# A graph network's prelude: written scatters in two lists, and a static degree walk

### What does this kernel compute?

```python
msgs = h[src]
agg = jax.ops.segment_sum(msgs, dst, num_segments=N)                       # stages 0 to 4: plain sums
deg = jax.ops.segment_sum(jnp.ones((src.shape[0],), h.dtype), dst, num_segments=N)
agg = agg / jnp.maximum(deg, 1.0)[:, None]
...
deg = jax.ops.segment_sum(edge_attr, dst, num_segments=N)                  # stages 5 to 13: weighted
w = dinv[src] * edge_attr * dinv[dst]
for l in range(NUM_LAYERS):
    for k in range(1, K + 1):
        x = jax.ops.segment_sum(w[:, None] * x[src], dst, num_segments=N)
        out = out + x @ W[l, k]
```

### What was edited?

The scatters write instead of adding. For that, `summed` first adds up on VectorE the edges that fall on one element: a lane is compared with itself moved by 1 to 40 places, and each edge takes the values of the equal ones. The count lanes are loaded from the inputs, not from the padded copy, and are two lists of 364 and 300 scatters; the second fills the dense groups from the sixth on, and stage 0 waits for it only there. Within a list a scatter waits for the landing of the one issued three before it (seven before it, for the weights and in the kernel before). Stages 0 to 4 gather 12 tiles, not 10. Stage 0 begins its edges at beat 90 of its 164. The degree walk has a fixed order, and each step is one product with two columns (ones and weights); it and the tables that it needs run beside the scatters. The scatters of the weights go into stages 1 to 4, and a gather waits until the sweep is near (`pace`). What only the general path needs has moved into that path.

```diff
-ZQ = 4
+ZQ = 2
+NEAR = 40
-EARLY = Split([4, 4, 2], [4] * 9 + [3], 160)
-LATE = Split([4, 4, 4, 4, 2], [4] * 7 + [3], 296)
-SPLITS = [EARLY] * 5 + [LATE] * 9
+FIRST = Split([4, 4, 4], [4] * 9 + [1], 90)
+EARLY = Split([4, 4, 4], [4] * 9 + [1])
+LATE = Split([4, 4, 4, 4, 2], [4] * 7 + [3])
+SPLITS = [FIRST] + [EARLY] * 4 + [LATE] * 9
+CUT = 5
+LISTS = [Lanes(192, 556, 4, 0, EARLY.ns * P, (EARLY.ns + 4 * CUT) * P),
+         Lanes(532, CHUNKS, 4, 4, (EARLY.ns + 4 * CUT) * P, N),
+         Lanes(296, CHUNKS, QS, 0, LATE.ns * P, N)]
...
+def pace(a, c):
+    p, (pair, slot) = SPLITS[a], divmod(c, CHP)
+    first = slot if slot < MIX else MIX + 2 * (slot - MIX) if slot < MIX + 3 else slot + 3
+    m = p.beat_of((pair * STP + first) // HB) * p.mm // p.beats
+    k, m = divmod(m, 4 * TILES)
+    ends = itertools.accumulate(o[3] * p.dense[k] for o in FROM[a].order)
+    return k * FROM[a].ng + sum(e <= m for e in ends) - AHEAD_UNITS
...
             # sync, fast path: the loads of the sweep
                     for k, w in enumerate(SPLITS[a].dense):
+                        for q in range(4):
+                            if a == 0 and k == 0:
+                                sp.wait_ge(scattered[q], LISTS[0].lap * 16)
+                            if a == 0 and k == CUT:
+                                sp.wait_ge(scattered[4 + q], LISTS[1].lap * 16)
...
             def scatter(which, i):
-                r, q = divmod(i, QS)
+                r, q = divmod(i, p.laps)
...
-                if done:
-                    pool.wait_ge(scattered[q], done * 16)
-                    pool.wait_ge(scattered[(q + 1) % QS], (done + (q == QS - 1)) * 16)
+                if r or which == 2:
+                    pool.wait_ge(scattered[p.first_lap + q], landings(q) * 16)
+                    pool.wait_ge(scattered[p.first_lap + (q + 1) % p.laps], (landings((q + 1) % p.laps) + (q == p.laps - 1)) * 16)
...
-                    in_=lane_val[which][:, at:at + 1], in_offset=None,
-                    compute_op=ALU.add).then_inc(scattered[q], 16)
+                    in_=lane_val[which][:, at:at + 1], in_offset=None).then_inc(scattered[p.first_lap + q], 16)
             def fast():
-                pool.wait_ge(lanes_ready, 1)
-                wait_zeroed(pool, EARLY, zeroed_counts, ZQ)
-                for i in range(EARLY.lane):
-                    scatter(0, i)
...
+                for which in range(2):
+                    pool.wait_ge(lanes_ready, which + 1)
+                    wait_zeroed(pool, EARLY, zeroed_counts, ZQ, None if which else 7 * CUT)
+                    for i in range(LISTS[which].lane):
+                        scatter(which, i)
                 pool.wait_ge(fast_go, 1)
...
+                        if a and c % 2 == 0 and pace(a, c) > 0:
+                            pool.wait_ge(unit_used, UNIT0[a] + pace(a, c))
                         pool.indirect_dma_start(out=ring_f[:, slot, :], out_offset=None, in_=rows_from[:, :],
...
-                        while a < STAGES and put * p.pairs * CHP < (c + 1) * (quota - WINDOW):
-                            scatter(1, a * quota + put)
+                        while 0 < a < STAGES and put * p.pairs * CHP < (c + 1) * (quota - WINDOW):
+                            scatter(2, (a - 1) * quota + put)
...
+            def tables_and_degrees():
...
+                for i, (p, c, side) in enumerate(DEGREE):
+                    if i % HB == 0:
+                        pe.wait_ge(hot_ready, i // HB + 1)
+                    ins = pe.matmul(pstep[0][:, 4 * p + 2 * side:4 * p + 2 * side + 2], hot[:, i % HOTS, :],
+                                    degree_of[:, p * CHP + c, :], start=i == 0, stop=i == len(DEGREE) - 1)
...
+            def summed(which):
...
+                for k in range(1, NEAR + 1):
+                    inner, outer = slice(0, p.lap - k), slice(p.lap - k, p.lap)
+                    link(V.tensor_tensor(eq, key[:, 0:p.lane], key[:, k:k + p.lane], ALU.is_equal))
+                    add3 = eq3
+                    if which == 2:
+                        V.tensor_tensor(part3[:, :, inner], eq3[:, :, inner], w3[:, :, inner], ALU.mult)
+                        link(V.tensor_tensor(part3[:, :, outer], eq3[:, :, outer], far3[:, :, 0:k], ALU.mult))
+                        add3 = part3
+                    link(V.tensor_tensor(v3[:, :, k:p.lap], v3[:, :, k:p.lap], add3[:, :, inner], ALU.add))
+                    link(V.tensor_tensor(v3[:, :, outer], v3[:, :, outer], add3[:, :, outer], ALU.add))
...
+            dve.wait_ge(lanes_in, 16 * (4 + 8 + 4))
+            for i in range(2):
+                summed(i)
             place(0)
...
             def fast():
+                V.memset(lanes[2][1].bitcast(I32), PAD_DST)
+                V.memset(lanes[2][4].bitcast(I32), 0)
+                V.memset(lanes[2][7], 0.0).then_inc(lanes_free, 1)
+                tables()
+                degree_walk()
+                degrees()
+                link(V.tensor_tensor(d2sq[:, :], dinv[:, 1, :], dinv[:, 1, :], ALU.mult))
+                dve.wait_ge(in_x, 32)
                 dve.sem_inc(fast_go, 1)
-                dve.wait_ge(lanes_in, 96 + 32)
-                place(1)
+                dve.wait_ge(lanes_in, 16 * (4 + 8 + 4 + 12))
+                summed(2)
+                place(2)
```

More of the change, by code:

```diff
@@ L50 @@
 UNIT = 4
-ZQ = 4
+ZQ = 2
+NEAR = 40
+WIDE = 680
+WALK = 15
 STG = 14
@@ L125 @@
 MOST = max(p.pairs for p in SPLITS)
[L126 to L129, removed]
+NS = TILES - 1
+RBLOCKS = -(-((TILES + 1) // 2) // RB)
+WINDOW = 40
+PAIRS = (TILES + 1) // 2
+EDGES = E + 66 * P
+BOUNDS = [(max(0, 17 * P * n - 1500) // (P * P), min((17 * P * n + 1500) // (P * P), CG - 1)) for n in range(1, TILES)]
+DEGREE = [(p, c, side) for p in range(PAIRS)
+          for c, side in [(c, 0) for c in range(WALK)] + [(c, i) for c in range(WALK, MIX + 3) for i in range(2)]
+          + [(c, 1) for c in range(MIX + 3, CHP)] if 2 * p + side < TILES]
+DBATCHES = -(-len(DEGREE) // HB)
+AHEAD_UNITS = 6
+def pace(a, c):
[5 more added lines that the diff above has]
+    return k * FROM[a].ng + sum(e <= m for e in ends) - AHEAD_UNITS
 def turning(beat):
@@ L194, in program @@
         flag_i = sb("flag_i", [1, 4], I32)
[L195 to L198, removed]
+        first_dst = sb("first_dst", [1, 4], I32)
+        bounds = sb("bounds", [1, 4])
+        pad_i = sb("pad_i", [P, 66], I32)
+        same = sb("same", [P, 2])
+        lane_idx = [sb(f"lane_idx{i}", [P, p.lane], I32) for i, p in enumerate(LISTS)]
+        lane_val = [sb(f"lane_val{i}", [P, p.lane]) for i, p in enumerate(LISTS)]
         f_src = sb("f_src", [P, MOST * CHP], I32)
         f_wgt = sb("f_wgt", [P, MOST * CHP])
-        f_dst = sb("f_dst", [P, MOST, STP])
+        f_dst = sb("f_dst", [P, PAIRS, CHP + MIX + 3 - WALK])
         begun = sb("begun", [P, NS + 1])
-        fits = sb("fits", [1, 4, MOST])
-        fit = sb("fit", [1, 1])
+        from_ = sb("from_", [P, NS + 1])
+        over = sb("over", [1, 2, NS])
+        fits = sb("fits", [1, 5, PAIRS])
+        fit = sb("fit", [1, 3])
         spare_i = sb("spare_i", [P, 3], I32)
@@ L529, in fast @@
-                for i in range(EARLY.lane):
-                    scatter(0, i)
-                wait_zeroed(pool, LATE, zeroed_weights, 1)
+                pool.wait_ge(off_ready, 1)
+                pool.wait_ge(e_out, 96)
+                for k in range(RBLOCKS):
+                    n = min(RB * CHP, (PAIRS - 1 - k * RB) * CHP + MIX + 3)
+                    for rows_, pad in ((rows_d.bitcast(I32), e_dst), (rows_w, e_wgt), (rows_s.bitcast(I32), e_src)):
+                        if pad is e_src and k * RB >= MOST:
+                            continue
+                        runs = pad.rearrange("(e a) -> e a", a=1)
+                        pool.indirect_dma_start(out=rows_[0:n, k, :], out_offset=None, in_=runs[:, :],
+                                                in_offset=bass.IndirectOffsetOnAxis(ap=off_i[0:n, k:k + 1], axis=0)
+                                                ).then_inc(fast_rows, 16)
@@ L794, in _ @@
             last.then_inc(p_tabs, 1)
-            pe.wait_ge(v_same, 1)
-            pe.matmul(pstep[1][0:1, 0:1], same[:, :], ones[:, 0:1], start=True, stop=True)
-            pe.wait_ge(v_begun, 1)
-            pe.matmul(pstep[1][:, 2:3 + NS], ones[:, :], begun[:, :], start=True, stop=True).then_inc(p_flag, 1)
-            pe.wait_ge(v_walk, 2)
-            for k in range(CG):
-                last = pe.transpose(pT[:, k * P:(k + 1) * P], dstep[:, k, :], ident[:, :])
-            last.then_inc(p_tabs, 1)
@@ new lines, in tables_and_degrees, with general @@
+                for i, (p, c, side) in enumerate(DEGREE):
[3 more added lines that the diff above has]
+                                    degree_of[:, p * CHP + c, :], start=i == 0, stop=i == len(DEGREE) - 1)
+                    if i % HB == HB - 1 or i == len(DEGREE) - 1:
+                        ins.then_inc(pe_step, 1)
```

(163 more changed lines are left out.)

400 lines of the change are left out of this document (187 added, 213 removed).

### Where does the old version spend its time?

One profiled execution on the slowest core, in us unless ns is written; L12 is line 12 of the kernel. 1 busy time (PEld: TensorE's weight loads), 2 busy tenths in 40 slices (PEclk: granted clock), 3 DMA queues, 4 the chain that ended last, 5 costly groups with the idle time before them and its releaser, 6 DMA issues.

```text
span 9670.7 us, 149234 instructions
## 1 busy us (share of the span) xinstructions
PE 7892.9 (82%) x61517; PEld 7667.1 (79%) x61518; DVE 2063.8 (21%) x7806; ACT 538.4 (6%) x1640; POOL 5580.0 (58%) x5057
## 2 busy tenths in 40 slices
PE   1999203999999999997878878788887878878888
PEld 1999202999989899997878878788887878878788
DVE  2455200101111111111212122211221322212133
ACT  0000000000000000000000000000000000000000
POOL 0488888757666475745546455454554545456453
PEclk5555556999999999998989989899898989989899
DMA  9982224887878788885666656666666666666665
GB/s 403 356 258 0 0 0 102 260 269 251 266 251 262 242 266 264 266 278 184 215 199 220 214 201 217 195 218 202 212 214 203 225 198 217 213 209 217 221 222 186
DMA packets 720693, 2079.04 MB, mean 215 GB/s; under 512 B 266703, under 2 KB 457459, under 8 KB 551903
## 3 DMA queue, kind: packets, MB, share of 16 engines
q1 hardware_dynamic: 312018, 1639.12, 48.9%
q0 software_dynamic: 296944, 252.44, 13.1%
q10 hardware_dynamic: 111132, 178.79, 4.9%
HBM read 1788.54 MB, written 281.36 MB: 214 GB/s over the span
## 4 chain that ended last, share of the span: by engine, by line
PE 39%; another core or an unknown queue 21%; issue 17%; POOL 15%; DMA 5%; ACT 1%; DVE 1%; ACTq 0%; POOLq 0%; DVEq 0%
PE pwide L903 31%; POOL counts L521 8%; PE pstep L928 6%; POOL ring_f L545 4%; POOL weights L521 4%; DMA counts<-zz 3%; DMA counts<-count_val,count_idx 1%; PE pwide L976 1%; PE pwide L941 1%; DMA weights<-wgt_val,wgt_idx 0%; ACT zz L633 0%; DMA ring_f<-table,f_src 0%; ACT acc L626 0%; PE pwide L971 0%
## 5 line engine op out<-in xcount | busy, mean ns | idle before, releaser
L545 POOL DMA_INDIRECT ring_f<-table,f_src x3636 | 3470.5, 954 | 3217.8 <-issue 966.4
L903 PE MATMUL pwide<-hcur,room 128*128 128x128 f32 x23618 | 2981.0, 282 | 886.7 <-DMA room<-counts 599.3
L903 PEld LDWEIGHTS pwide<-hcur,room 128*128 128x128 f32 x23618 | 2844.4, 197 | 969.3 <-issue 957.0
L903 PE MATMUL pwide<-acc,room 128*128 128x128 f32 x22834 | 2916.6, 283 | 363.9 <-issue 357.3
L903 PEld LDWEIGHTS pwide<-acc,room 128*128 128x128 f32 x22834 | 2774.7, 198 | 447.6 <-issue 440.4
L1303 DVE TENSOR_SCALAR hot<-iota,f_dst,f_wgt 128x128 f32<-128x128 f32 x3159 | 886.7, 351 | 2509.3 <-PE pstep L928 1387.3
L928 PE MATMUL pstep<-ring_f,hot 128*128 128x128 f32 x8268 | 1259.8, 287 | 154.2 <-issue 108.7
L928 PEld LDWEIGHTS pstep<-ring_f,hot 128*128 128x128 f32 x8268 | 1116.2, 202 | 182.1 <-issue 153.0
L521 POOL DMA_INDIRECT counts<-count_val,count_idx x672 | 1049.5, 1562 | 311.3 <-issue 199.6
L521 POOL DMA_INDIRECT weights<-wgt_val,wgt_idx x536 | 861.5, 1607 | 163.4 <-issue 159.2
L1302 DVE TENSOR_SCALAR hot<-iota,f_dst 128x128 f32<-128x128 f32 x975 | 221.0, 304 | 1459.6 <-issue 621.7
(11 more groups left out here) (222 smaller groups left out, 1871.3 us busy)
## 6 DMA issues: line engine op xcount, KB each, us to landing
room<-weights SPq DMA_DIRECT2D x693, 1024.0 KB
room<-counts SPq DMA_DIRECT2D x495, 1024.0 KB
counts<-zz ACTq DMA_DIRECT2D x70, 1792.0 KB
room<-weights SPq DMA_DIRECT2D x162, 768.0 KB
weights<-zz SPq DMA_DIRECT2D x56, 1792.0 KB
room<-counts SPq DMA_DIRECT2D x100, 768.0 KB
ring_f<-table,f_src POOLq DMA_INDIRECT x3636
room<-weights SPq DMA_DIRECT2D x63, 512.0 KB
```

The lines of the kernel that those rows point to most:

```text
L545: pool.indirect_dma_start(out=ring_f[:, slot, :], out_offset=None, in_=rows_from[:, :], in_offset=bass.IndirectOffsetOnAxis(ap=f_src[:, c: ...
L903: ins = pe.matmul(bank[:, j * P:(j + 1) * P], room[:, n % SLOTS, (o * w + j) * P:(o * w + j + 1) * P], x_of(a)[:, first + o, :], start=beg ...
```

### How long did it take before?

| | before |
|---|---|
| median of 3 runs | 9682.3 us |
| profiled execution, its own time | 9672.49 us |
| its span | 9670.7 us |
| mean granted TensorE clock | 0.862 |
| PE busy | 7892.9 us (82%) |
| POOL busy | 5580.0 us (58%) |
| DVE busy | 2063.8 us (21%) |
| ACT busy | 538.4 us (6%) |

### What was expected?

Serial GpSimd scatters were taken to bound the path before stage 0, TensorE the early stages after it. Stage 0's end at 1580 plus 7513 for thirteen stages minus 56 gave 9037 us; predicted 9040, between 8800 and 9270.

### Did it help?

Run time went up by 4.0%.

The changed kernel takes 10064.7 us (median of 8 runs, 10047.1 to 10102.5), the kernel before 9684.5 us beside it (8 runs): a ratio of 1.0398, 95% interval 1.0384 to 1.0412. It is slower by 380 us, where 9040 us was forecast.

What follows compares the result with a forecast made beforehand.

Steps and rivals of the forecast that it cites:

- A written scatter is cheaper than one that adds, 1.7 and 1.43 us with the waits.: Count scatters before and during stage 0: 1.7 us each for the first list (610 us), 1.43 for the second 300 (430 us).
- Stages 1 to 4 lose 14 us each.: Four early stages after stage 0: 98 sweep products fewer, 39 edge products more, 59 of about 0.24 us saved per stage.
- The degree walk runs beside the scatters and should end ahead of them.: Before stage 0: some 980 one-hots and the weight list's summing run on VectorE beside the scatters and end before them.
- The forecast end of stage 0, 1580 us: Stage 0 sweeps half under the second list, stalls to 1280 us, then needs 300 us for 216 gathers and half a sweep.
- not 240: Start of the scatters: zeroing awaited to about 185 us, summing of about 50 and 40 us, row gathers first; first scatter at 240.
- The late stages stay.: Late stages, after the four early ones: left alone in the forecast, with no change in time counted.
- The way to be slower: landings at 2.4 us a scatter all along, and 10 us of pacing a stage.: Landings of 7.3 us with three in flight, pacing in thirteen stages: about 9720 us; chance of slower 0.04.

### Why was the prediction wrong?

The main cause: when GpSimd issues indirect DMAs without addition back to back, one each 1.25 us, TensorE is held to one record each 2.8 us on average instead of one each 0.12 to 0.21 us. Taking the addition out of the scatters put them into that state. With the addition put back alone, the changed kernel takes 9620.7 us, ratio 0.9929 (0.9911 to 0.9948), instead of 10064.7 us, ratio 1.0398; with the addition taken out alone, the old kernel goes to 1.0664 (1.0636 to 1.0691). The forecast gave this hold-up no term. Its sum was 1059 us short of the span: some 534 us up to the end of stage 0 and some 606 in stages 1 to 4, less some 81 that the late stages gave back.

- *A written scatter is cheaper than one that adds, 1.7 and 1.43 us with the waits.* Right: 0.99 us busy for 1.56, and 664 in 1014 us, 1.64 us each in the first list and 1.38 in the second. (364 at 1.7 us make 619 us and not the 610 of the sum, which changes little.) The price of the part was right; what it did to another engine was not in the sum.
- *Stages 1 to 4 lose 14 us each.* This is the step that failed most. They took 682 us each (2728 / 4) against 544.5 before, 137 us more, 550 in all. The forecast counted TensorE's records and took their pitch from a stretch with additions between the gathers. There GpSimd alternated two gathers at 1.27 us with one addition at 1.9, and TensorE kept its pace; with writes in place of the additions all come at 1.25 us. Memsets behind the writes, more work for GpSimd, shortened these stages from 2709 to 2374 us on one chip. And with the addition put back, where the hold-up is mostly gone, they still took 568 us each and not the 530 forecast: TensorE waited there 58 us for gathered rows (29 before the change) and once 32 us for the weights.
- *The degree walk runs beside the scatters and should end ahead of them.* Failed: it ended at 1418 us, 33 us behind the last scatter. It had passed 0.213 us a record until the zeroing ended; then the scatters no longer waited for their landings, ran back to back, and its last products took 2.8 us a record. With 157 of the 979 products left out stage 0 ended at 1853 instead of 2114 us. The forecast end of stage 0, 1580 us, was too low by more than that. The first scatter went out at 372 us, not 240: the summing of the two lists took 93 us, as forecast, but VectorE began only at 178 us, when the edges had been loaded. And once the walk no longer held the sweep, the sweep itself crawled while the second list was written (153 records in 200 us).
- *The late stages stay.* They took 91 us less, 5254 for 5345. Pacing their gathers, which spreads runs of them, fits with that, since memsets between the old kernel's gathers shorten them too (569 us each, for 598 without them on the same chip); pacing was not tried alone.
- *The way to be slower: landings at 2.4 us a scatter all along, and 10 us of pacing a stage.* The time came out on that side for another reason. Scatters took 2.0 us each only beside the zeroing, and the late stages, which are paced, became shorter.

The trace of the kernel before had the answer: in its late stages, runs of gathers at 1.25 us stand beside TensorE's records 2.80 us apart, idle put down to "issue". The forecast read only the early stages, where TensorE was 97% busy.

The Trainium skill, page "SBUF — State Buffer", section "Who interferes with whom", says that DMA never contends with a compute engine, and lists GpSimd's interference with VectorE only. The runs here show a case that it does not list: the engine held up is TensorE, while the DMA engines are 2% busy. That the hold-up lies at SBUF's ports is not shown.

Open is what couples the two engines. The runs show that the pitch of the issues decides, or something that goes with it, and that neither the direction of the transfer (gathers do it, writes do it) nor the load of the DMA engines does (with the addition taken out alone, 32 records passed in 100 us at a DMA share of 0.78 as at 0.02). In that run the records of a burst of 16 started at their usual pitch, and VectorE, waiting for them, went on only 40 us after the last had ended; there the delay shows behind the products, not in their start. Whether GpSimd's issue or the handling of its descriptors is what holds TensorE was not tried, nor whether the recording of each instruction has a part in it: every run here has a span and a clock from such records.

### What carries over to other kernels?

A cheaper instruction on an engine off the critical path can slow the engine on it: before making GpSimd's indirect DMAs faster, look in the trace for stretches where they already run back to back, and read TensorE's record pitch there, not only its busy share. Idle time of TensorE put down to "issue", at an even pitch far above that of its neighbours, is a sign to line it up with the other engines' timelines. It can also hide as a wait for another engine: the old walk, held up, idled 41 us at a time "for VectorE", which itself waited. Where GpSimd has time to spare, spacing its DMAs (waits, other work, the form with addition) can pay: memsets between gathers took the old kernel to 0.975 of its time in one run.

### What did the hardware show that was not expected?

- In a long run of indirect DMAs at 1.25 us TensorE passes one record each 2.80 us; it recovers about 4 us after the run ends. At 1.44 us it passed 97 records in 30 us, at 1.25 us 17.
- The same scatter takes 1.56 us to issue with addition and 0.96 to 0.99 us without.
- The granted clock did not tell the pace of the walk: 0.213 us a record at a granted 1.00 (the upper of the two levels, 2.4 GHz) in the changed kernel, and in the kernel with the addition taken out, once its scatters had ended, 464 records in 98.8 us at 0.50 (1.2 GHz), the same pitch.
